# Gating the output weights of an attention layer on VectorE in eight pieces instead of on GpSimd in four

## What was changed

The loop that gated `wo` leaves GpSimd's program. VectorE gates it in eight pieces of 128 x 512 (two heads each): the first ahead of the first division, four behind the divisions of steps 0 to 3, two ahead of those of steps 4 and 5, one behind the loop. The maximum of pair 1 goes ahead of the division of pair 0. TensorE's output projection now waits for the piece of its pair.

```diff
--- before.py
+++ after.py
@@ -311,13 +311,6 @@
             pool.wait_ge(s("ln_modulated0"), KT)
             pool.wait_ge(s("rows_read"), 2)
             pool.tensor_tensor(gate_rows[:, 1, :], gate_rows[:, 0, :], row_b[:, 1, :], ALU.mult).then_inc(s("gate_bias_rows"), 1)
-            pool.wait_ge(s("gates"), ROWS)
-            for g in range(GROUPS):
-                pool.wait_ge(s(f"ld_o{g}"), 16)
-                pool.tensor_tensor(wo[:, g, :, :], wo[:, g, :, :],
-                                   gate_bc[:, 0, :].unsqueeze(1).to_broadcast([P, HPG, DIM]), ALU.mult)\
-                    .then_inc(s("weights_gated"), 1)
-
             for i in range(SPLIT_MB // 2):
                 two = slice(2 * i, 2 * i + 2)
                 pool.wait_ge(s("w2_gated"), i + 1)
@@ -546,8 +539,7 @@
             def out_project(p):
 
                 pe.wait_ge(s("attention"), p + 1)
-                if p % 2 == 0:
-                    pe.wait_ge(s("weights_gated"), p // 2 + 1)
+                pe.wait_ge(s("weights_gated"), p + 1)
                 for a in range(2):
                     mm = pe.matmul(bank_o[:, 0:DIM], at[:, p % AT, a, :], wo[:, p // 2, 2 * (p % 2) + a, :],
                                    start=(p == 0 and a == 0), stop=(p == PAIRS - 1 and a == 1))
@@ -815,23 +807,40 @@
                     dve.tensor_tensor((x_gate if j < 2 else x_base)[:, half], bank_gates[j][:, P:2 * P], xm[:, half], ALU.add)\
                        .then_inc(s("residuals"), 1)
 
+            def gate_wo(i):
+
+                g, two = i // 2, slice(2 * (i % 2), 2 * (i % 2) + 2)
+                if i == 0:
+                    dve.wait_ge(s("gates"), 2)
+                if i % 2 == 0:
+                    dve.wait_ge(s(f"ld_o{g}"), 16)
+                dve.tensor_tensor(wo[:, g, two, :], wo[:, g, two, :], gate_bc[:, 0, :].unsqueeze(1).to_broadcast([P, 2, DIM]),
+                                  ALU.mult).then_inc(s("weights_gated"), 1)
+
             for p in range(2):
                 qk_biased(p)
             residuals()
             softmax_max(0)
+            softmax_max(1)
+            gate_wo(0)
             softmax_divide(0)
-            softmax_max(1)
             qk_biased(2)
             softmax_divide(1)
             for p in range(PAIRS - 2):
                 if p:
                     qk_biased(p + 2)
-
                 if 1 <= p <= MB // 2:
                     gate_w2(p - 1)
                 softmax_max(p + 2)
                 attention_biased(p)
+                if p == 4:
+                    gate_wo(5)
+                if p == 5:
+                    gate_wo(6)
                 softmax_divide(p + 2)
+                if p < 4:
+                    gate_wo(p + 1)
+            gate_wo(7)
             attention_biased(PAIRS - 2)
             attention_biased(PAIRS - 1)
```

## What the kernel has to compute

```python
shift1, scale1, gate1, shift2, scale2, gate2 = split(timestep_embed @ ada_w + ada_b, 6)
x1 = ln(x) * (1 + scale1) + shift1
q, k, v = heads(x1 @ qkv_w + qkv_b)
attn = softmax(q @ k.T * DH ** -0.5) @ v
x = x + gate1 * (attn @ out_w + out_b)
x2 = ln(x) * (1 + scale2) + shift2
x = x + gate2 * (gelu(x2 @ ffn_w1 + ffn_b1) @ ffn_w2 + ffn_b2)
```

## Where the time went without the edit

| | before |
|---|---|
| median of 3 runs | 80.25 us (79.89 to 80.65) |
| the profiled execution: its time, span of its slowest core | 81.11 us, 79.3 us |
| spans of the 8 cores | 75.8 to 79.3 us |
| busy PE, DVE, ACT, POOL (share of the span) | 73.7 (93%), 38.6 (49%), 31.1 (39%), 20.3 us (26%) |
| share of the chain that ended last | PE 77%, DVE 11%, DMA 4%, ACT 3% |
| gating of `wo` on POOL (L317) | 4 instructions, 2355 ns each |
| biasing of queries and keys on DVE (L776) | 8 instructions, 686 ns each |
| exponentials of the pairs on ACT (L675) | 16 instructions, 363 ns each |

### Profiler output for the unedited kernel

One profiled execution on the slowest core, in us unless ns is written; L12 is line 12 of the kernel. 1 busy time (PEld: TensorE's weight loads), 2 busy tenths in 40 slices (PEclk: granted clock), 3 DMA queues, 4 the chain that ended last, 5 costly groups with the idle time before them and its releaser, 6 DMA issues.

```text
span 79.3 us, 1687 instructions; the slowest of 8 cores (75.8 to 79.3 us)
## 1 busy us (share of the span) xinstructions
PE 73.7 (93%) x666; PEld 62.6 (79%) x666; DVE 38.6 (49%) x90; ACT 31.1 (39%) x88; POOL 20.3 (26%) x29
## 2 busy tenths in 40 slices
PE   6999999999999999769999999999999998999960
PEld 6789888678878968637999993999949884989940
DVE  0022996163541372783767865368633524528420
ACT  6118006596039034243415041440414391855410
POOL 6560000000002019920029000799970000030000
PEclk9999999999999999999999988888888999999999
DMA  0629969999999953901958668680000000000001
GB/s 8 209 31 314 314 215 308 317 322 324 335 291 339 345 200 93 405 37 17 353 180 240 273 192 341 161 359 17 0 0 0 0 0 8 0 0 0 0 0 66
DMA packets 3751, 13.11 MB, mean 165 GB/s; under 512 B 416, under 2 KB 800, under 8 KB 3488
## 3 DMA queue, kind: packets, MB, share of 16 engines
q1 hardware_dynamic: 3744, 13.02, 49.8%
HBM read 12.88 MB, written 0.13 MB: 164 GB/s over the span
## 4 chain that ended last, share of the span: by engine, by line
PE 77%; DVE 11%; DMA 4%; ACT 3%; issue 1%; DVEq 0%
PE bank L501 17%; PE bank L511 10%; PE bank L552 9%; PE bank L597 5%; PE bank L542 5%; PE bank L427 5%; PE bank L521 5%; DVE max_cols L728 4%; DMA head<-front_dram 4%; PE bank L380 3%; PE bank L530 3%; PE bank L343 3%; DVE prob L789 3%; PE bank L337 2%; PE bank L453 2%; PE bank L359 1%
## 5 line engine op out<-in xcount | busy, mean ns | idle before, releaser
L501 PE MATMUL bank<-x,wqk 128*128 128x128 f32 x128 | 16.5, 287 | 0.1
L501 PEld LDWEIGHTS bank<-x,wqk 128*128 128x128 f32 x128 | 15.8, 202 | 0.3 <-DVE x L224 0.3
L317 POOL TENSOR_TENSOR wo<-wo,gate_bc 128x1024 f32<-128x1024 f32 x4 | 9.4, 2355 | 18.4 <-DMA wo<-w_out_dram 13.6
L337 PE MATMUL bank<-const-float32-1.0 128*128 128x128 f32 x64 | 10.4, 308 | 0.8 <-PEq L903 0.8
L337 PEld LDWEIGHTS bank<-const-float32-1.0 128*128 128x128 f32 x64 | 9.3, 218 | 1.4 <-issue 1.1
L675 ACT ACTIVATE prob<-bank,nmax 128x128 f32<-128x128 f32 x16 | 5.7, 363 | 10.6 <-DVE nmax L783 10.6
L511 PE MATMUL bank<-wv,x 128*128 128x512 f32 x16 | 8.4, 653 | 0.0
L552 PE MATMUL bank<-wo,at 128*128 128x256 f32 x32 | 8.3, 387 | 0.0
L783 DVE TENSOR_REDUCE nmax<-bank 128x2 f32<-128x256 f32 x8 | 3.4, 423 | 8.4 <-PE bank L521 8.4
L776 DVE SCALAR_TENSOR_TENSOR qk<-bank,qk_b 128x512 f32<-128x512 f32 x8 | 5.5, 686 | 3.8 <-PE bank L501 3.7
L542 PEld LDWEIGHTS bank<-prob_t,v_sb 128*128 128x128 f32 x32 | 5.2, 203 | 2.0 <-issue 1.4
(11 more groups left out here) (101 smaller groups left out, 105.6 us busy)
## 6 DMA issues: line engine op xcount, KB each, us to landing
wqk<-w_qk_dram SPq DMA_DIRECT2D x8, 512.0 KB, 8.1
wv<-w_v_dram SPq DMA_DIRECT2D x4, 512.0 KB, 11.8
wo<-w_out_dram SPq DMA_DIRECT2D x4, 512.0 KB, 8.6
exp<-w_dram SPq DMA_DIRECT2D x2, 1024.0 KB, 6.8
ada<-ada_w_dram SPq DMA_DIRECT2D x3, 512.0 KB, 8.5
head<-front_dram SPq DMA_DIRECT2D x1, 257.5 KB, 3.1
w_o<-wo_t_dram SPq DMA_DIRECT2D x1, 256.0 KB, 5.2
tab<-table_dram SPq DMA_DIRECT2D x1, 163.0 KB, 3.0
```

The costliest lines, as they stand in the source:

```text
L317: pool.tensor_tensor(wo[:, g, :, :], wo[:, g, :, :], gate_bc[:, 0, :].unsqueeze(1).to_broadcast([P, HPG, DIM]), ALU.mult)\
L337: pe.matmul(bank[:, 0:P], ones, ones, start=True, stop=True)
L501: mm = pe.matmul(bank_qk[p % 2][:, w * D:(w + 1) * D], wqk[:, p, k, w, :], x1[:, k, :], start=(k == 0), stop=(k == KT - 1))
```

## Timing with the edit

Change in run time: -2.8%.

The changed kernel takes 78.1 us (77.63 to 78.37, 4 runs) against 80.31 us, a ratio of 0.9721 (95% interval 0.9653 to 0.9789): 2.2 us less. The forecast was 79.15 us, the range 78.4 to 80.4. Medians and ratios in this document leave out slow executions, those more than 1.5% above the fastest of their kernel: five of 13 of the kernel before that were measured beside the experiments, and two of ten of one experiment.

A forecast was written before the change was run, and what follows sets the result against it. TensorE was taken to set the pace in the attention pairs, busy 93% of the span. Sum: 80.25 - 1.5 (early hole closed) + 0.4 (pieces delaying pair 4) = 79.15 us, range 78.4 to 80.4.

The forecast's parts named there:

- The early hole: TensorE's first transposition of probabilities waits 1.3 us for VectorE's division; closing it, with a faster transposition, gains 1.5 us.
- The eight pieces: VectorE's 5.4 us of gating, mostly in idle time; biasing for pair 3 just fits, pair 4 loses 0.4 us.
- one real hole: Between the pairs' first projection and the layer norm behind them, TensorE's only real wait is 1.3 us at the first transposition.
- late multiplications: GpSimd's third and fourth output-weight multiplications; a division beside the third took 0.99 us, but the sum has no term for them.
- One core stands for the kernel: Unstated assumption: one profiled timeline's waits and times in the attention pairs were summed into the kernel's forecast of 79.15 us.
- The other side: Scores of pairs 3 and 4 delayed 0.6 us each, lower clock some 0.7 us a pair: 80.65 us; chance of slower 0.10.

## Afterwards

### Why the prediction had the direction and not the size

The main cause of the 2.2 us: a division of VectorE's that began while GpSimd multiplied the output weights stood still until GpSimd was done, and TensorE waited for it or for what stood behind it in VectorE's queue. That happened early on every core (1.3 us at the first transposition of the profiled execution) and a second time on those cores where a load of weights landed just ahead of a division (0.8 to 1.5 us on three of the eight). With the multiplications on VectorE both holes are gone. With GpSimd made to multiply value weights for nobody beside the changed kernel they came back: in the one execution of it the six cores that kept their clock took 78.6 to 80.8 us, in place of 74.9 to 76.4 (the kernel took 83.3 us, its two slowest cores at a lower clock for a while).

- *The early hole is worth 1.5 us.* Right. On core 6, which lost only 0.08 us elsewhere, the stage of the pairs (from the first projection of the pairs to the first feed-forward matmul) took 43.11 us before and 41.47 us with no gating on either engine: 1.6 us between them.
- *The eight pieces in which VectorE now gates cost 0.4 us, at pair 4; pair 3 just fits and later ones have room.* Too little. They cost 0.93 us (42.40 us against 41.47 with the gating left out): the scores of pairs 3, 4 and 6 each come 0.2 to 0.4 us late, since a piece of 0.68 us stands ahead of the biasing that feeds them. Pair 4 lost 0.38 us, as forecast; pairs 3 and 6, put at nothing, lost 0.25 and 0.23, and 0.08 stayed at the first transposition.
- *The waits show one real hole, so the sum is 1.5 - 0.4 = 1.1 us off the time.* This is the step that failed: it put GpSimd's late multiplications, the third and the fourth, at nothing. The prediction had seen a division of 0.99 us beside the third multiplication, and put nothing of it into the gain; on that core the waits do not list it, and it cost TensorE 0.2 us (the scores behind it took 0.64 us in place of 0.45). That core was the slowest of its execution by its clock, 0.81 from 48 to 60 us, and had no second hole. On other cores the same collision reached TensorE: core 3 lost 1.5 us more when the division of pair 5 began 0.11 us behind the fourth multiplication and took 2.52 us. With the two late multiplications alone moved to VectorE the kernel took 79.02 us against 80.37, which is 1.35 us less although the early hole stood; with the early ones moved too it took 78.1, another 0.9. On core 6 alone, which had no second hole, the whole change was worth 43.11 - 42.40 = 0.7 us, less than the sum: the two misses, pieces too cheap and late multiplications at nothing, went opposite ways.
- *One core stands for the kernel.* It does not here. Over the eight executions of the kernel before that were measured beside the experiments, a core's span was 77.3 us in the mean and the slowest core's 78.55 in the median; after the change 75.7 and 76.3. So the mean core gained 1.6 us, and the slowest another 0.7. With the late multiplications alone moved the slowest core is already within 0.6 us of the mean one, with the early ones alone still 1.0 us above it. Those executions left spans and no waits, so that the late holes made the gap in each of them is concluded, not seen.
- *The late multiplications matter more to the time than the early ones.* The prediction had it the other way. With the late two alone moved to VectorE the kernel was at 0.983 of before (0.975 to 0.992), though the early hole of 1.3 us stood on all cores. With the early two alone moved it was at 0.998 (0.993 to 1.003): VectorE reached the division beside the third multiplication sooner, a piece of its own followed, and then all eight cores waited 0.3 to 1.45 us for the biasing of pair 4. The two halves do not add up to the whole, as each leaves a multiplication in the way of something.
- *The other side: the denser TensorE spends one more pair at the lower granted clock.* It did not come. The granted clock was 1.000 on all cores in all four runs after. Nor is the clock the gain: in the profile of before cores 4 and 5 ran at 0.81 for some 12 us, but in all 13 executions of before that were measured beside the experiments every core's clock was at least 0.996 in the mean, and the median was 80.37 us all the same.

The Trainium skill has the mechanism: its page SBUF — State Buffer, section "Who interferes with whom", says that a VectorE instruction with two SBUF inputs contends with a GpSimd instruction that reads SBUF, that the order of issue decides which of the two is blocked, and that a VectorE instruction with at most one SBUF input (outside modes that use two ports) does not contend. The traces agree on each point. Divisions and gatings that began behind GpSimd's instruction stretched from 0.42 and 0.68 to as much as 2.52 us and ended 0.3 to 0.6 us behind it, while a biasing out of PSUM beside it took its 0.68 us. On cores 3 and 5 of the kernel before the order was the other: GpSimd's third multiplication began 0.08 and 0.07 us behind a gating of VectorE's, which kept its 0.68 us, and took 2.82 and 2.83 us in place of 2.36.

### What to carry to other kernels

When GpSimd and VectorE both work on operands in SBUF, cost a GpSimd instruction as time in which VectorE's two-operand work may stand still for its whole length (here up to 2.4 us), whoever needs the result; its idle engine time is not free. Where the start of such an instruction hangs on a load, the collision falls differently on every core and every run, and the slowest core pays for it: read the waits and the stage length on all cores before summing from one. A hole that is closed early moves all that follows against the transfers, so try the halves of a change before crediting one of them.

### What was not expected of the hardware

In the profiled execution of before, cores 4 and 5 were granted 0.81 of the clock from 48 to 60 us, cores 0 and 1 a mean of 0.989 over the span, while 2, 3, 6 and 7 stayed at 0.996 or more. A projection of a pair took 2.31 us on cores 4 and 5 in that stretch and 1.95 at full clock. The Trainium skill's page TensorE: Matmul & The Clock Gate, section "Seeing it yourself", names a third state of 13/16 (81.2%) that a current limit sets for a whole die. The figure agrees with the 0.81; that two cores of a die had it and the other two did not differs from the page. In the four executions of the changed kernel every core was granted 1.000. What brought it on was not tried.
